# Attention steps with four score and maximum pairs in one run, one whole value product, and separate banks for scores and maxima

## The edit

The order within a step: the four score blocks are issued in one run, each with one maximum block beside it, then the whole value product of 512 columns, then M. The banks: score blocks and M take turns on banks 0, 1 and 2, the maximum units alternate between banks 3, 4 and banks 5, 6, so each unit is read by one reduction. The maxima run 16 units ahead and not 12, so 48 units and not 44 lie in the part before attention. M is a matmul in the one-pass type f32r, and the split maxima `nm` have that type.

```diff
-    nm = sb("nm", [P, 2, HPP, 2, QH // P])
+    nm = sb("nm", [P, 2, HPP, 2, QH // P], f32r)
+    identr = sb("identr", [P, P], f32r)
...
-    S_LEAD, M_LAG, PV_LAG = 12, 5, 2
+    S_LEAD, M_LAG, PV_LAG = 16, 5, 2
...
-                if o == 0 or c % 2:
-                    yield from two()
+                yield from two()
...
         first, second = [maxima(N_FRONT + 2 * g + k) for k in range(2)]
-        cut = [[x for x in m if x[0] == "S"] for m in (first, second)]
-        yield ("ST", g, 0)
-        yield from cut[0][0:1]
-        yield ("ST", g, 1)
-        yield from cut[0][1:2]
+        beside = [x for x in first + second if x[0] == "S"]
+        for i in range(4):
+            yield ("ST", g, i)
+            yield from beside[i:i + 1]
+        if g >= PV_LAG:
+            yield ("PV", g - PV_LAG)
         yield from [x for x in first + second if x[0] == "M"]
-        if g >= PV_LAG:
-            yield ("PV", g - PV_LAG, 0)
-        yield ("ST", g, 2)
-        yield from cut[1][0:1]
-        yield ("ST", g, 3)
-        yield from cut[1][1:2]
-        if g >= PV_LAG:
-            yield ("PV", g - PV_LAG, 1)
...
-    BANKS = (0, 4, 1, 5, 2, 6, 3)
-
     def bank_of(event):
-        if event[0] == "M" and event[1] == 0:
-            return 7
-        if event[0] == "S" and event[1] < N_FRONT:
+
+        if event[0] == "S":
             return 3 + 2 * (event[1] % 2) + event[2]
-        return BANKS[turns[event] % 7]
+        turn = a_turn[event]
+        return (turn - 1) % 3 if turn else 7
...
             def free_bank(event):
 
-                n = turns.get(event)
-                if event[0] == "S" and event[1] < N_FRONT:
+                if event[0] == "S":
                     if event[2] == 0 and event[1] >= 2:
                         pe.wait_ge(s_wread, event[1] - 1)
-                elif n is None:
-                    pass
-                elif n < 7:
-
-                    if bank_of(event) >= 3:
-                        pe.wait_ge(s_wread, N_FRONT - 1 + (bank_of(event) >= 5))
-                else:
-                    who, count = reader[n - 7]
-                    pe.wait_ge(s_aread if who == "scalar" else s_wread, count)
+                elif a_turn[event] >= 4:
+                    pe.wait_ge(s_aread, a_turn[event] - 2)
                 return banks[bank_of(event)]
...
-                nc.tensor.transpose(dst[0:32, 0:P], nm[:, half % 2].rearrange("p h l t -> p (h l t)"), identf[:, :]).then_inc(s_afull, 1)
+                nc.tensor.matmul(dst[0:32, 0:P], nm[:, half % 2].rearrange("p h l t -> p (h l t)"), identr[:, :],
+                                 start=True, stop=True).then_inc(s_afull, 1)
...
-                cols = slice(part * QC // 2, (part + 1) * QC // 2)
                 for i in range(4):
-                    last = nc.tensor.matmul(banks[7][32 * i:32 * i + VW, cols], v_all[:, p, kt, i // 2, :], probs[:, g % 4, i, cols],
-                                            start=(kt == 0 and part == 0), stop=(kt == TPB - 1 and part == 1), tile_position=(0, 32 * i))
-                if part:
-                    last.then_inc(s_pv, 1)
+                    last = nc.tensor.matmul(banks[7][32 * i:32 * i + VW, :], v_all[:, p, kt, i // 2, :], probs[:, g % 4, i, :],
+                                            start=(kt == 0), stop=(kt == TPB - 1), tile_position=(0, 32 * i))
+                last.then_inc(s_pv, 1)
...
-                if high == low + 1:
-                    nc.vector.tensor_reduce(two, ring[:, low:high + 1, :], X, ALU.max).then_inc(s_wread, 1)
-                else:
-
-                    nc.vector.tensor_reduce(two[:, 0:1], banks[low], X, ALU.max)
-                    nc.vector.tensor_reduce(two[:, 1:2], banks[high], X, ALU.max).then_inc(s_wread, 1)
+                nc.vector.tensor_reduce(mpart[:, half % 2, h, t, 2 * kh:2 * kh + 2], ring[:, at_bank:at_bank + 2, :], X,
+                                        ALU.max).then_inc(s_wread, 1)
```

More of the change, by code:

```diff
@@ L262, in of_step @@
         first, second = [maxima(N_FRONT + 2 * g + k) for k in range(2)]
-        cut = [[x for x in m if x[0] == "S"] for m in (first, second)]
-        yield ("ST", g, 0)
-        yield from cut[0][0:1]
-        yield ("ST", g, 1)
-        yield from cut[0][1:2]
-        yield from [x for x in first + second if x[0] == "M"]
-        if g >= PV_LAG:
-            yield ("PV", g - PV_LAG, 0)
-        yield ("ST", g, 2)
-        yield from cut[1][0:1]
-        yield ("ST", g, 3)
-        yield from cut[1][1:2]
-        if g >= PV_LAG:
-            yield ("PV", g - PV_LAG, 1)
+        beside = [x for x in first + second if x[0] == "S"]
[4 more added lines that the diff above has]
+            yield ("PV", g - PV_LAG)
+        yield from [x for x in first + second if x[0] == "M"]
     def closing():
         for g in range(N_STEP - PV_LAG, N_STEP):
-            for part in range(2):
-                yield ("PV", g, part)
+            yield ("PV", g)
     def attention():
@@ L286, in attention @@
         yield from closing()
-    turns, a_turn, reader = {}, {("M", 0): 0}, []
+    a_turn = {("M", 0): 0}
     for event in attention():
@@ L292, in program @@
             a_turn[event] = len(a_turn)
-            reader.append(("scalar", a_turn[event] + 1))
-        elif event[0] == "S":
-            reader.append(("vector", event[1] + 1))
-        else:
-            continue
-        turns[event] = len(turns)
-    BANKS = (0, 4, 1, 5, 2, 6, 3)
     def bank_of(event):
-        if event[0] == "M" and event[1] == 0:
-            return 7
-        if event[0] == "S" and event[1] < N_FRONT:
+        if event[0] == "S":
             return 3 + 2 * (event[1] % 2) + event[2]
-        return BANKS[turns[event] % 7]
+        turn = a_turn[event]
+        return (turn - 1) % 3 if turn else 7
     def s_place(n):
@@ L587, in _ @@
             key_ones(0)
+            nc.gpsimd.tensor_copy(identr[:, :], identf[:, :]).then_inc(s_ident, 1)
             nc.gpsimd.memset(v_all[:, :, :, :, HD:VW], 1.0).then_inc(s_ones, 1)
@@ L771, in pv @@
             def pv(event):
-                _, g, part = event
+                _, g = event
                 p, s = divmod(g, STEPS)
                 half, kt = divmod(g, TPB)
[L775 to L781, removed]
-                cols = slice(part * QC // 2, (part + 1) * QC // 2)
+                if g == 0:
+                    pe.wait_ge(s_ones, 1)
+                if kt == 0 and half:
+                    pe.wait_ge(s_pve, half)
+                pe.wait_ge(s_aread, a_turn["ST", g, 3] + 1)
                 for i in range(4):
-                    last = nc.tensor.matmul(banks[7][32 * i:32 * i + VW, cols], v_all[:, p, kt, i // 2, :], probs[:, g % 4, i, cols],
-                                            start=(kt == 0 and part == 0), stop=(kt == TPB - 1 and part == 1), tile_position=(0, 32 * i))
-                if part:
-                    last.then_inc(s_pv, 1)
+                    last = nc.tensor.matmul(banks[7][32 * i:32 * i + VW, :], v_all[:, p, kt, i // 2, :], probs[:, g % 4, i, :],
+                                            start=(kt == 0), stop=(kt == TPB - 1), tile_position=(0, 32 * i))
+                last.then_inc(s_pv, 1)
             for event in front_events():
@@ L792, in _ @@
                 elif event[0] == "M":
-                    pe.wait_ge(s_ident, 2)
+                    pe.wait_ge(s_ident, 3)
                     max_rows(event)
@@ L1125, in largest @@
                 dve.wait_ge(s_nmstep, 2 * half + 1)
-                nc.vector.tensor_copy(nm[:, slot, :, 0, :].bitcast(f32r), nmax[:, slot]).then_inc(s_nmstep, 1)
+                nc.vector.tensor_copy(nm[:, slot, :, 0, :], nmax[:, slot]).then_inc(s_nmstep, 1)
                 dve.wait_ge(s_nmstep, 2 * half + 2)
-                nc.vector.tensor_tensor(nm[:, slot, :, 1, :], nmax[:, slot], nm[:, slot, :, 0, :], ALU.subtract).then_inc(s_nm, 1)
+                nc.vector.tensor_tensor(nm[:, slot, :, 1, :], nmax[:, slot], nm[:, slot, :, 0, :].bitcast(f32), ALU.subtract).then_inc(s_nm, 1)
             def inverse(k):
@@ L1137, in largest_of @@
                 half, t, kh, h = s_place(n)
-                low, high = sorted(bank_of(("S", n, c)) for c in range(2))
-                two = mpart[:, half % 2, h, t, 2 * kh:2 * kh + 2]
+                at_bank = bank_of(("S", n, 0))
                 dve.wait_ge(s_wfull, n + 1)
-                if high == low + 1:
-                    nc.vector.tensor_reduce(two, ring[:, low:high + 1, :], X, ALU.max).then_inc(s_wread, 1)
-                else:
-                    nc.vector.tensor_reduce(two[:, 0:1], banks[low], X, ALU.max)
-                    nc.vector.tensor_reduce(two[:, 1:2], banks[high], X, ALU.max).then_inc(s_wread, 1)
+                nc.vector.tensor_reduce(mpart[:, half % 2, h, t, 2 * kh:2 * kh + 2], ring[:, at_bank:at_bank + 2, :], X,
+                                        ALU.max).then_inc(s_wread, 1)
                 if n % PER_HALF == PER_HALF - 1:
```

## The computation

```python
q = q * cos + rotate_half(q) * sin
k = k * cos + rotate_half(k) * sin
scores = jnp.einsum('bhqd,bhkd->bhqk', q, k) / np.sqrt(HD).astype(np.float32)
attn = jax.nn.softmax(scores, axis=-1)
out = jnp.einsum('bhqk,bhkd->bhqd', attn, v)
```

## The kernel as it stood

| what | value |
|---|---|
| time, median of 3 runs | 2402.59 us (2398.0 to 2406.66) |
| profiled execution, its own time | 2408.94 us |
| span of the profiled execution | 2407.0 us |
| granted clock, mean | 0.945 |
| busy over the span | PE 2209.1 us (92%), DVE 2059.6 us (86%), ACT 1765.1 us (73%), POOL 447.8 us (19%) |
| granted clock, 200 to 1200 us | 1.00 in each window read |

### Profiler output for the unedited kernel

The page is one execution under the profiler, slowest core; times in us unless marked ns, Lnnn a source line. Parts: engine busy times, 40 slices in busy tenths (PEclk is TensorE's granted clock), DMA queues, the critical chain, the costliest instruction groups (busy, mean ns, idle before and its releaser), DMA issues.

```text
span 2407.0 us, 51819 instructions
## 1 busy us (share of the span) xinstructions
PE 2209.1 (92%) x18812; PEld 1322.0 (55%) x18812; DVE 2059.6 (86%) x3258; ACT 1765.1 (73%) x3403; POOL 447.8 (19%) x316
## 2 busy tenths in 40 slices
PE   7999999999999999999999996735999999999992
PEld 3433333333333333333333334625999999999992
DVE  4679999999999999999999942655889898989885
ACT  2248888888888888888878884214888888888881
POOL 7540000000000000000220000672222222222222
PEclk9979999999999999999999997657999999999996
DMA  7340222022202240221122000345555554545335
GB/s 236 103 115 5 33 31 33 5 47 35 33 4 33 40 107 10 32 32 23 34 31 33 5 12 22 138 150 166 134 126 163 148 125 125 143 125 160 73 52 155
DMA packets 111904, 185.16 MB, mean 77 GB/s; under 512 B 26048, under 2 KB 84928, under 8 KB 102720
## 3 DMA queue, kind: packets, MB, share of 16 engines
q1 hardware_dynamic: 89376, 153.73, 25.0%
q0 software_dynamic: 21600, 28.46, 6.3%
q10 hardware_dynamic: 768, 0.79, 0.1%
HBM read 193.68 MB, written 58.43 MB: 105 GB/s over the span
## 4 chain that ended last, share of the span: by engine, by line
PE 53%; DVE 35%; POOL 5%; issue 3%; ACT 2%; DMA 1%; SPq 0%; ACTq 0%; POOLq 0%; DVEq 0%
DVE mpart L1142 27%; PE ring L911 14%; PE ring L768 11%; PE pv_bank L784 10%; PE ring L892 7%; PE pv_bank L892 7%; POOL slots L665 3%; DVE mpart L1145 3%; DVE mpart L1146 2%; PE ring L877 1%; PE ring L698 1%; PE ring L746 1%; ACT part L1002 1%; ACT probs L1017 1%; PE ring L693 0%
## 5 line engine op out<-in xcount | busy, mean ns | idle before, releaser
L1017 ACT ACTIVATE probs<-ring 128x512 f32<-128x512 f32 x2048 | 1112.4, 595 | 190.9 <-PE ring L768 68.4
L1142 DVE TENSOR_REDUCE mpart<-ring 128x2 f32<-128x1024 f32 x883 | 1071.3, 1223 | 48.7 <-PE ring L746 45.0
L768 PE MATMUL ring<-kq 50*128 50x512 f32 x2048 | 756.6, 449 | 12.3 <-DVE mpart L1142 8.7
L746 PE MATMUL ring<-kq 48*128 48x512 f32 x2048 | 750.2, 451 | 5.9 <-DVE mpart L1142 5.7
L784 PE MATMUL pv_bank<-probs,v_all 128*32 128x256 f32 x8192 | 662.3, 396 | 6.1 <-ACT part L1002 6.1
L768 PEld LDWEIGHTS ring<-kq 50*128 50x128 f32 x2048 | 306.4, 187 | 444.2 <-DVE mpart L1142 301.3
L911 PE MATMUL ring<-x_r,w_r 128*128 128x256 f32 x2832 | 396.2, 287 | 6.1 <-DVE w_r L1299 4.6
L784 PEld LDWEIGHTS pv_bank<-probs,v_all 128*32 128x32 f32 x8192 | 162.4, 108 | 374.7 <-issue 201.2
L911 PEld LDWEIGHTS ring<-x_r,w_r 128*128 128x128 f32 x2832 | 364.2, 194 | 6.6 <-issue 4.7
L1061 ACT ACTIVATE arena<-ring,bup_sb 128x256 f32<-128x256 f32 x472 | 242.7, 514 | 129.8 <-PE ring L911 127.6
L746 PEld LDWEIGHTS ring<-kq 48*128 48x128 f32 x2048 | 305.0, 187 | 25.7 <-DVE mpart L1142 21.2
(11 more groups left out here) (144 smaller groups left out, 1493.2 us busy)
## 6 DMA issues: line engine op xcount, KB each, us to landing
v_all<-w_exp SPq DMA_DIRECT2D x118, 1024.0 KB
kq<-turned SPq DMA_DIRECT2D x180, 128.0 KB, 6.0
turned<-stage SPq DMA_DIRECT2D x32, 512.0 KB, 3.9
arena<-slots SPq DMA_DIRECT2D x59, 264.0 KB, 3.1
bdn_sb<-b_exp SPq DMA_DIRECT2D x59, 128.0 KB, 2.1
arena<-x_t SPq DMA_DIRECT2D x8, 512.0 KB, 5.9
attn<-part SPq DMA_DIRECT2D x128, 32.0 KB
den<-inverses SPq DMA_DIRECT2D x64, 64.0 KB, 2.3
```

Of the source, the lines that this page charges most:

```text
L746: last = nc.tensor.matmul(dst, kq[rows, p % 2, 0, q_at:q_at + P], kq[rows, p % 2, 1, k_at:k_at + QC], start=True, stop=True)
L768: nc.tensor.matmul(dst, kq[rows, p % 2, 1, kt * P:(kt + 1) * P], kq[rows, p % 2, 0, q_at:q_at + QC], start=True, stop=True).then_inc(s_afu ...
L1017: nc.scalar.activation(probs[:, g % 4, i, :], bank, ACT.Exp, scale=float(1.0 / np.sqrt(HD))).then_inc(s_aread, 1)
L1142: nc.vector.tensor_reduce(two, ring[:, low:high + 1, :], X, ALU.max).then_inc(s_wread, 1)
```

## A guess before measuring

The prediction took a 2.62 us chain through ScalarE and the value product to bound each step: 34 us with maxima, 4 us without and 5 us in front made 43 us more, so 2446 us, range 2390 to 2500.

## Measured

The kernel now needs 3.1% more time.

The kernel became slower: 2482.36 us (median of 4 runs, 2476.54 to 2485.85) against 2404.62 us before on the same chip, a ratio of 1.0314 with the 95% interval [1.0282, 1.0346]. The span of the profiled execution grew from 2407.0 to 2478.2 us, by 71.2 us. Every ratio in this document leaves out runs more than 1.5% above the fastest of their kernel, which is one run in all.

The account below looks back on a forecast made before the run.

Parts of the forecast that it names:

- What bounds the step before, and what the change takes from TensorE: Each attention step: VectorE needs 2.45 us, TensorE alone twice 1.23 us; after the change TensorE alone some 2.1 us.
- The value product of twice the columns at 1.0 us: TensorE in each step: the whole value product takes about 1.0 us, estimated from 0.57 us for half.
- The chain of 2.60 us: Each step: fourth score block's bank free and TensorE restarted after 1.27 us, then fourth pair 0.33, value product 1.0.
- The restart of TensorE after ScalarE's end: Before the fourth pair: TensorE restarts about 0.14 us after ScalarE releases the bank, as at M.
- The fourth pair: In each step, after TensorE's restart and before the value product: the last pair takes 0.33 us.
- 2495 us for a restarted pair that costs 0.1 us more: Each step: if the restarted pair also pays weight load and drain, 0.1 us, the kernel ends near 2495 us.
- 34 us for the steps with maxima: Attention steps with maxima: 0.07 us more on each of 490 steps, 34 us in all.
- the 0.02 us forecast: Steps with maxima: M's share lifts the step from 2.60 to 2.62 us.
- 5 us for four more units in front: The part before attention: four more maximum units there add up to 5 us.
- 4 us for the steps without maxima: The last 22 attention steps, without maxima: 0.16 us more each, 4 us in all.
- At most 15 us are to be won.: VectorE in each step: its floor stays near 2.5 us, so reading each unit at once wins at most 15 us.

## Review

### Why the direction was right and the size too small

The prediction was 2446 us, 43 us more than before; measured were 2482.4 us, 78 us more. The main cause of the 3.1% is a wait of TensorE on ScalarE inside each step. With three banks, the fourth score block waits until the first block of its own step has been made and read, and the value product stands behind the fourth block, so nothing fills the wait. It closes a chain of 2.60 us a step. With a fourth bank for the scores, and order and value product left as changed, the kernel took 2368.8 us against 2482.4; with the old order on the new banks it took 2411.6 us, no measurable difference from the 2404.8 us of the kernel before. The second cause is a granted clock that fell to 0.50 in the last steps: with idle products beside the score blocks there it stayed at 1.00, and the kernel took 2450.4 us. By this the fallen clock makes some four tenths of the loss (32.0 of 78 us), and it lasted only where the wait was: with a fourth bank and no wait the clock held 1.00 in these steps.

- **What bounds the step before, and what the change takes from TensorE.** The prediction had three engines nearly even and TensorE's own need falling to about 2.1 us. The runs fit this and show it only for steps without maxima: with four score banks such a step took 2.05 us (49.3 us for 24), and with the new order on the old ring of seven banks 1.96 us (from 1485.17 to 1487.13 us). ScalarE's exponentials followed each other without a gap in both, so these times bound TensorE's own need from above.
- **The value product of twice the columns at 1.0 us, from 0.57 us for half.** Right: 1.00 us from its start to the next block (803.32 to 804.32).
- **The chain of 2.60 us.** Right in its sum and in its members, with two terms off that cancel, and that is luck. The restart of TensorE after ScalarE's end was taken as 0.14 us from the restart at M and measured 0.04 us. The fourth pair, which restarts from a standstill, was priced like a pair in a stream, 0.33 us, and measured 0.42 us to the start of the value product (802.90 to 803.32). The chain of waits is 0.53 us to fill and be seen, 0.61 exponential, 0.04, 0.42 and 1.00. The prediction also named 2495 us for a restarted pair that costs 0.1 us more; the total lies near that, but not for this reason, as the cheaper restart took it back.
- **34 us for the steps with maxima (0.07 us on each of 490).** Measured 29.9 us in the profiled executions, for 488 steps. On the mean a step grew from 2.58 to 2.65 us, the 0.07 us forecast. From 300 us on it grew by 0.09 us, to 2.64 us: the steps at the end of each half, where the maximum blocks wait for VectorE, add 0.04 us to the 2.60 us and not the 0.02 us forecast (one such step took 3.6 us, 859.3 to 862.9). That would be 44 us over 490 steps; two steps fewer in this stretch are worth 5 us, and the rest, some 9 us, was given back where attention begins: the granted clock was 0.66 to 0.91 from 150 to 180 us instead of 0.50. Whether the change brought that about was not tested.
- **5 us for four more units in front.** Measured 5.2 us in this execution; the four experiments, with the same units in front, measured 4.7 to 8.0 us.
- **4 us for the steps without maxima.** This is the step that failed. It assumed full clock throughout, 2.62 us a step. So it was at first, 2.60 us a step; then the granted clock fell to 0.50 and a step took 4.07 us. In all these steps took 32.9 us more, 28 us when the two additional steps are left out. The kernel before had shown 1.00 in such steps, but also a TensorE that hardly ever paused (busy 53.8 of 54 us). In the changed kernel it paused 0.45 us in nearly each step ahead of the fall. Putting idle products beside the score blocks cut the pause to 0.22 us, held the clock at 1.00, and brought the 24 steps from 87.4 to 62.9 us. Dealing the seven banks out in one ring as before, with the new order kept, took the wait out of these steps instead: 48.4 us, with a clock of 1.00 except for some 7 us behind a single pause of 1.46 us. Blocks without a partner and without a pause held it at 1.00. Whether the idle products helped as partners or by filling half of the pause stays open. The Trainium skill, in TensorE: Matmul & The Clock Gate, section A second HAM failure mode: psum-queue depth-cycling, reports a kernel in which TensorE idled for short moments between groups of matmuls, often enough that its clock swung between the two levels. The trace agrees in that short pauses in each step went ahead of the fall, and differs in that the clock did not swing but stayed at 0.50 for the remaining 69 us of these steps.
- **"At most 15 us are to be won."** Wrong too, by arithmetic: a floor near 2.5 us against 2.55 over 490 steps is 25 us, and the tail gains as well. With the fourth bank the kernel was 36.0 us faster than before (2368.8 against 2404.8): 2.50 us a step instead of 2.55, and 49.3 us for the last 24 steps instead of 54.5 for 22. So the run of four pairs and the whole value product can be a gain where the banks suffice; with three score banks the gain is lost. That kernel left half the keys of odd units out of the maximum, at equal work for each engine, so it is a test of the cause and not a finished kernel. The old order with a fourth bank was not run.

### What to carry to other kernels

Count the banks against the longest run of blocks that are issued without other work between them: a run of n blocks on n - 1 banks waits for the reader of its own first block, and the whole latency (fill, reader's start, reader's work, restart) lies bare if the long independent product stands behind the run instead of inside it. Here one bank more was worth 113.6 us, the clock of the last steps included. And when a change adds a pause to TensorE's thinnest stretch, read the granted clock there: 24 steps out of 512 lost 28 us, the other 488 lost 35 us.

### What the hardware showed that was not expected

The granted clock fell to 0.50 though TensorE never stood still for longer than 0.46 us at a time in the steps ahead of the fall (busy 15.0 of the 18 us from 1446 to 1464 us). It stayed at 1.00 when unneeded products were added: 4.07 us a step with four blocks, 2.6 us with eight. Once the clock is down, the pause of the matmuls in a step is shorter, in brackets, and the clock stays down all the same:

```profile
1504.54 0.79 PE L746 MATMUL ring<-kq 50*128 50x512 f32 x1 [0.26 <-ACT probs L992]
```

Steps with unpaired blocks and hardly a pause held 1.00 (the kernel before, and the one with four score banks), and so did steps with pairs and a pause of 0.18 to 0.32 us. What lies between these cases the runs don't show.

Single longer pauses did the same. From 200 us to the last score block the six traces have nine single pauses of TensorE of over 1.2 us, most of them waits for VectorE. After seven of these the granted clock went to 0.50; after two, of 1.35 and 1.46 us, it stayed at 1.00. Of seven pauses of 0.6 to 1.1 us one, of 0.68 us, was followed by a fall. With the old order on the new banks a pause of 1.71 us, ending at 515.05 us, was followed by a clock of 0.50 until 542 us.

VectorE's two reads of one bank (in the kernel with four score banks) took 1218 ns, the same as the read of two adjacent banks.
